# Row-norm statistics moved from VectorE to ScalarE's second results, six expert numbers to a register, more staging buffers

### What does this kernel compute?

```python
h = layernorm(x)                                   # 8192 rows of 128
x_inner, z = split(h @ W_in.T)                     # 256 each
xc = silu(causal_conv4(x_inner))
delta, B, C = split(xc @ W_x.T)                    # 256, 16, 16
delta = softplus(delta @ W_dt.T + b_dt)
state = exp(delta * A) * state + B * xc            # 16 states x 256 channels, scan over 256 steps
y = (sum(state * C) + xc * D) * silu(z)
x = x + layernorm(y @ W_out.T)                     # norm 1 of the change
f = layernorm(x)                                   # norm 2 of the change
scores = softmax(f @ router_w.T + router_bias); top 4 of 32, weights divided by their sum
moe = sum over the 4 picks of weight * down(silu(gate f) * up f)
x = x + layernorm(moe + sdown(silu(sgate f) * sup f))
```

### Which lines change?

- The statistics of both norms inside the scan: the batch-norm instructions of VectorE go. ScalarE copies the rows with their sum as a second result, then squares them with the mean as bias and the sum of squares as a second result. For norm 1 the copy out of PSUM, one instruction before, is cut in four; for norm 2 the copy writes to a buffer that is free, and its output isn't used.
- The expert numbers of six tiles lie in one register instead of four: 60 registers instead of 88. The 22 of the first part are loaded one at a time in units 12 and 13 of the scan, the others one at a time ahead of a group, where before they came 22 at a time.
- Units 9 to 15 are staged in seven buffers of their own, which the shared expert uses later. Units 9 to 13 are loaded at the end of the scan, 14 right behind, 15 at group 10; before, two buffers took turns, at every sixth group.
- The second pair of PSUM banks for the gate and up products is taken from step 17 on, before from step 20.

```diff
-ONE_PRODUCT = 20
+ONE_PRODUCT = 17
 EPS = 1e-5
-FIELD, FIELD_BITS = 7, 5
+FIELDS, HALF, FIELD_BITS = 6, 3, 5
+REGISTERS = [-(-n // FIELDS) for n in PART_TILES]
+FIRST_REGISTER = [sum(REGISTERS[:q]) for q in range(NPART)]
+NUMBERS_AT = (12, 13)
...
+            s_late = [msem(f"s_late{i}") for i in range(UNITS - SCATTERED_IN_SCAN)]
+            late_stage = [hsb[i // HST][:, i % HST, :].rearrange("p (j d) -> p j d", d=DM)
+                          for i in range(UNITS - SCATTERED_IN_SCAN)]
+
+            def stage_of(v):
+
+                return stage[v % 2][:] if v < SCATTERED_IN_SCAN else late_stage[v - SCATTERED_IN_SCAN]
...
+            def load_stage(eng, v):
+                eng.wait_ge(s_stx, 16 * (v + 1))
+                if v >= SCATTERED_IN_SCAN:
+                    eng.dma_start(stage_of(v), unit_rows(xn2_dram, v)).then_inc(s_late[v - SCATTERED_IN_SCAN], 16)
+                    return
+                if v >= 2:
+                    eng.wait_ge(*scattered(v - 2))
+                eng.dma_start(stage_of(v), unit_rows(xn2_dram, v)).then_inc(s_st[v % 2], 16)
...
+                for v in range(SCATTERED_IN_SCAN, last - 1):
+                    load_stage(sp, v)
...
+                load_stage(sp, last - 1)
...
-                    for v in range(SCATTERED_IN_SCAN, UNITS):
-                        if g == 5 + 6 * (v - SCATTERED_IN_SCAN):
-                            sp.wait_ge(s_stx, 16 * (v + 1))
-                            load_stage(sp, v)
+                    if g == 10:
+                        load_stage(sp, last)
...
+                def numbers(q, first, end):
+
+                    most = (NE - 1) * sum(1 << FIELD_BITS * i for i in range(HALF))
+                    at = FIRST_REGISTER[q]
+                    end = min(end, REGISTERS[q])
+                    if first >= end:
+                        return
+                    values = nc.values_load_multi_w_load_instructions(
+                        te_dram[at + first:at + end].unsqueeze(0), engines=[mybir.EngineType.PE], min_val=0,
+                        max_val=most | most << 16, skip_runtime_bounds_check_because="its six numbers are minima with NE - 1")[1]
+                    for n, value in zip(range(first, end), values):
+                        packed[q, n] = value
+
+                def column(g, j, width):
+
+                    q = part_of_group(g)
+                    n = (g - FIRST_GROUP[q]) * GT + j
+                    value, i = packed[q, n // FIELDS], n % FIELDS
+                    low = FIELD_BITS * (i % HALF) + 16 * (i // HALF)
+                    shift = low - width.bit_length() + 1
+                    if shift > 0:
+                        return value >> shift & (NE - 1) * width
+                    return (value & NE - 1 << low) << -shift
...
+                def early_numbers(u, i):
+
+                    if u in NUMBERS_AT:
+                        if i == 0:
+                            pe.wait_ge(s_teo, 16)
+                        n = NUMBERS_AT.index(u) * 11 + i
+                        numbers(0, n, n + 1)
...
                     times_d(u, 1)
                     sum_states(u, 1)
+                    early_numbers(u, 1)
                     project_z(u + 1, 0)
...
-                def experts(first, end):
-
-                    most = (NE - 1) * sum(1 << FIELD + FIELD_BITS * j for j in range(GT))
-                    return zip(range(first, end), nc.values_load_multi_w_load_instructions(
-                        te_dram[first:end].unsqueeze(0), engines=[mybir.EngineType.PE], min_val=0,
-                        max_val=most, skip_runtime_bounds_check_because="its four numbers are minima with NE - 1")[1])
-
-                def column(packed, j, width):
-
-                    shift = FIELD + FIELD_BITS * j - width.bit_length() + 1
-                    moved = packed >> shift if shift > 0 else packed << -shift
-                    return moved & (NE - 1) * width
...
-                QG = ALL_GROUPS // 4
+                    for n in numbers_used(g):
+                        packed.pop((part_of_group(g), n))
+
                 last, last_part = UNITS - 1, NPART - 1
-                pe.wait_ge(s_teo, 16 * last_part)
-                es = dict(experts(0, QG))
                 sum_states(last, 13)
-                es.update(experts(QG, 2 * QG))
                 sum_states(last, 14)
                 sum_states(last, 15)
                 transposed2(last - 1)
                 tokens_T(0)
                 out_proj(last)
+                pe.wait_ge(s_teo, 16 * last_part)
                 pe.wait_ge(s_ew, 64)
                 for g in range(ALL_GROUPS):
-                    if g == QG:
+                    numbers(1, g, g + 1)
+                    if g == FIRST_GROUP[2] - 20:
                         pe.wait_ge(s_teo, 16 * NPART)
-                    if g in (QG, 2 * QG):
-                        es.update(experts(g + QG, g + 2 * QG))
-                    gate_up(g, es[g])
+                    if g >= FIRST_GROUP[2] - 20:
+                        numbers(2, g - FIRST_GROUP[2] + 20, g - FIRST_GROUP[2] + 21)
+                    gate_up(g)
...
-                def rstd(mv, ln, rs, ng, s_mv, s_ln, s_rs, s_ng, u):
-
-                    if not has(u):
-                        return
-                    act.wait_ge(s_mv, u + 1)
-                    act.activation(ln[:], mv[:, :, 1], ACT.Ln, bias=eps[:]).then_inc(s_ln, 1)
-                    act.activation(ng[:], mv[:, :, 0], ACT.Copy, scale=-1.0).then_inc(s_ng, 1)
+                def spread(src, unused, sums, sq, ln, rs, ng, s_sums, s_sq, s_ln, s_rs, s_ng, u):
+
+                    act.wait_ge(s_sums, u + 1)
+                    act.activation(ng[:], sums[:], ACT.Copy, scale=-1.0 / DM).then_inc(s_ng, 1)
+                    act.wait_ge(s_ng, u + 1)
+                    for j in range(TPU):
+                        t = act.activation(unused[:, j, :], src(j), ACT.Square, bias=ng[:, j:j + 1], accum_out=sq[:, j:j + 1])
+                    t.then_inc(s_sq, 1)
+                    act.wait_ge(s_sq, u + 1)
+                    act.activation(ln[:], sq[:], ACT.Ln, bias=eps[:], scale=1.0 / DM).then_inc(s_ln, 1)
                     act.wait_ge(s_ln, u + 1)
                     act.activation(rs[:], ln[:], ACT.Exp, scale=-0.5).then_inc(s_rs, 1)
+
+                def out_moments(b):
+                    if not has(b):
+                        return
+                    if b > 0:
+                        act.wait_ge(s_mnm, b)
+                        act.wait_ge(s_res, b)
+                    spread(lambda j: raw[:, j, :], mo, msum, msq, mln, mrs, mng, s_raw, s_msq, s_mln, s_mrs, s_mng, b)
+
+                def x2_moments(b):
+                    if not has(b):
+                        return
+                    act.wait_ge(s_res, b + 1)
+                    if b > 0:
+                        act.wait_ge(s_nnm, b)
+                        act.wait_ge(s_stx, 16 * b)
+                        act.wait_ge(s_T2, b)
+                    for j in range(TPU):
+                        t = act.activation(xn2[:, j, :], X2[:, b * TPU + j, :], ACT.Copy, accum_out=nsum[:, j:j + 1])
+                    t.then_inc(s_nsum, 1)
+                    spread(lambda j: X2[:, b * TPU + j, :], xn2, nsum, nsq, nln, nrs, nng,
+                           s_nsum, s_nsq, s_nln, s_nrs, s_nng, b)
...
-                        act.wait_ge(s_mmv, b)
                         act.wait_ge(s_mo, b)
-                    act.activation(raw[:].rearrange("p j d -> p (j d)"), PB[:], ACT.Copy).then_inc(s_raw, 1)
+                    for j in range(TPU):
+                        t = act.activation(raw[:, j, :], PB[:, j * P:(j + 1) * P], ACT.Copy, accum_out=msum[:, j:j + 1])
+                    t.then_inc(s_raw, 1)
...
-                    rstd(nmv, nln, nrs, nng, s_nmv, s_nln, s_nrs, s_nng, u - 2)
+                    x2_moments(u - 2)
                     x_norm(u + 2)
...
-                    rstd(mmv, mln, mrs, mng, s_mmv, s_mln, s_mrs, s_mng, u - 1)
+                    out_moments(u - 1)
                     decays(u + 1, 1)
...
-                def moments(src, st, mv, s_st, s_mv, u):
-                    for j in range(TPU):
-                        t = dve.bn_stats(st[:, j, :], src(j))
-                    t.then_inc(s_st, 1)
-                    dve.wait_ge(s_st, u + 1)
-                    for j in range(TPU):
-                        t = dve.bn_aggr(mv[:, j, :], st[:, j, :])
-                    t.then_inc(s_mv, 1)
...
-                def out_moments(b):
-                    if not has(b):
-                        return
-                    dve.wait_ge(s_raw, b + 1)
-                    if b > 0:
-                        dve.wait_ge(s_mng, b)
-                    moments(lambda j: raw[:, j, :], mst, mmv, s_mst, s_mmv, b)
-
-                def x2_moments(b):
-                    if not has(b):
-                        return
-                    dve.wait_ge(s_res, b + 1)
-                    if b > 0:
```

(91 more changed lines are left out.)

6 lines of the change are left out of this document (1 added, 5 removed).

### What did one profiled run look like?

How to read it: one execution, slowest core, us unless ns; L and a number is a source line. 1 busy time by engine, 2 the same in 40 slices (tenths; PEclk the granted TensorE clock), 3 DMA queues, 4 the chain that set the end, 5 groups by cost and what they waited for, 6 DMA issues and landing times.

```text
span 1642.5 us, 19957 instructions
## 1 busy us (share of the span) xinstructions
PE 1427.1 (87%) x5560; PEld 814.6 (50%) x5560; DVE 1319.0 (80%) x1927; ACT 872.5 (53%) x1583; POOL 1170.8 (71%) x764
## 2 busy tenths in 40 slices
PE   5988988998998979989889877669899799999993
PEld 2433434434444334434334323348789699966652
DVE  7999999999999999999999999924543255566664
ACT  5647747757757547576576444334354344424343
POOL 1667667667667558999889859974557767777775
PEclk9999999999999899999999979979999899999996
DMA  6232332432422314332223212566757577633332
GB/s 197 104 126 80 133 113 93 135 111 92 136 111 93 116 60 157 130 115 81 101 92 107 101 49 93 173 202 174 208 169 211 161 192 207 182 95 97 91 102 74
DMA packets 172538, 207.80 MB, mean 127 GB/s; under 512 B 17684, under 2 KB 137236, under 8 KB 163732
## 3 DMA queue, kind: packets, MB, share of 16 engines
q1 hardware_dynamic: 154036, 169.28, 32.7%
q0 software_dynamic: 16384, 33.59, 7.0%
q10 hardware_dynamic: 2016, 3.67, 0.8%
HBM read 129.40 MB, written 77.07 MB: 126 GB/s over the span
## 4 chain that ended last, share of the span: by engine, by line
PE 27%; POOL 25%; issue 23%; ACT 13%; DVE 10%; SPq 1%; DMA 0%; POOLq 0%; DVEq 0%; ACTq 0%
POOL rows L1391 9%; POOL ARENA L1321 9%; ACT ARENA L1116 6%; PE RB L907 5%; PE Y L714 5%; POOL xs_scratch L136 5%; DVE RB L1445 4%; PE RB L931 4%; PE PAB L907 3%; PE PAB L645 2%; DVE ARENA L1451 2%; PE Y L898 2%; PE Y L920 2%; PE PAB L655 1%; PE RB L695 1%
## 5 line engine op out<-in xcount | busy, mean ns | idle before, releaser
L1321 POOL TENSOR_TENSOR ARENA<-ARENA 128x2048 f32<-128x2048 f32 x128 | 580.3, 4534 | 205.9 <-DVE ARENA L1451 204.6
L1451 DVE TENSOR_TENSOR_SCAN ARENA<-ARENA,RB 128x1024 f32<-128x1024 f32 x256 | 585.4, 2287 | 9.3 <-DVE RB L1445 0.5
L714 PE MATMUL Y<-ARENA,idf 128*128 128x512 f32 x1024 | 501.3, 613 | 24.9 <-issue 12.9
L1116 ACT ACTIVATE ARENA<-dl,Aneg 128x510 f32<-128x510 f32 x512 | 337.3, 709 | 230.3 <-DVE ARENA L1451 229.4
L136 POOL DMA_INDIRECT xs_scratch<-stage,IDX x256 | 250.9, 980 | 112.2 <-issue 68.7
L1391 POOL DMA_INDIRECT rows<-ys_scratch,IDX x256 | 246.1, 962 | 90.6 <-issue 81.5
L1445 DVE TENSOR_TENSOR RB<-xc,RB 128x1024 f32<-128x1024 f32 x256 | 309.5, 1209 | 0.7 <-PE RB L695 0.7
L714 PEld LDWEIGHTS Y<-ARENA,idf 128*128 128x128 f32 x1024 | 197.4, 196 | 205.8 <-issue 163.5
L695 PE MATMUL RB<-bcs,selb 96*128 96x512 bf16 x512 | 159.5, 394 | 112.9 <-DVE ARENA L1451 109.2
L695 PEld LDWEIGHTS RB<-bcs,selb 96*128 96x128 bf16 x512 | 40.5, 99 | 287.0 <-DVE ARENA L1451 194.3
L645 PE MATMUL PAB<-xnT,wcomb 128*128 128x512 f32 x256 | 123.5, 607 | 2.2 <-DVE wcomb L1664 2.2
(11 more groups left out here) (171 smaller groups left out, 1920.3 us busy)
## 6 DMA issues: line engine op xcount, KB each, us to landing
ARENA<-c_scratch SPq DMA_DIRECT2D x64, 1024.0 KB, 4.8
xs_scratch<-zrow SPq DMA_DIRECT2D x88, 256.0 KB, 6.5
xg<-xs_scratch SPq DMA_DIRECT2D x88, 256.0 KB, 4.0
ys_scratch<-yo SPq DMA_DIRECT2D x88, 256.0 KB
xn_scratch<-xn SPq DMA_DIRECT2D x16, 256.0 KB, 2.6
xn2T_scratch<-xn2T SPq DMA_DIRECT2D x16, 256.0 KB
stage<-xn_scratch SPq DMA_DIRECT2D x16, 256.0 KB, 3.6
xs_scratch<-stage,IDX POOLq DMA_INDIRECT x256, 2.3
```

Source lines behind the costliest of these rows:

```text
L714: t = pe.matmul(Y[h][:], idf[:], state[k % H_RING][:, i * UT:(i + 1) * UT], start=False, stop=p == NPAIR - 1 and i == NP2 - 1)
L1116: t = act.activation(a[:, i, :, 1:SEQ], dl[:, u % 2, h, :, 1:SEQ], ACT.Exp, scale=Aneg[:, h, n:n + 1])
L1321: pool.tensor_tensor(state_pair[p % (H_RING // NH)], state_pair[p % (H_RING // NH)], Cq[n % CQ_RING][:, at_c:at_c + CW].unsqueeze(1).to_br ...
L1451: dve.tensor_tensor_scan(state[k % H_RING], decay[k % A_RING], RB[k % 2][:], 0.0, ALU.mult, ALU.add).then_inc(s_scan, 1)
```

### How long did it take before?

| | before |
|---|---|
| median of the runs, us | 1644.45 |
| the profiled execution, us | 1644.36 |
| its span, us | 1642.5 |
| PE, DVE, ACT, POOL busy over the span | 87%, 80%, 53%, 71% |
| scan instruction, x256 (DVE) | 2287 ns |
| multiply ahead of it, x256 (DVE) | 1209 ns |
| BATCH_NORM_AGGREGATE (DVE), from 960 to 1140 us | 157 ns |
| decay exponential, x512 (ACT) | 709 ns |
| state times C, x128 (POOL) | 4534 ns |

### What did the forecast say?

The prediction took VectorE as the scan's limit and GpSimd as busy without a pause behind it. Gains of 23 (scan), 14 (register loads) and 10 us (staging) made 47 us, so 1597 us, between 1568 and 1626.

### What happened to the run time?

Run time stayed within half a per cent, up by 0.49%.

| | before | after |
|---|---|---|
| median, us (8 runs each) | 1643.26 | 1650.36 |
| range, us | 1640.54 to 1645.59 | 1648.38 to 1654.39 |
| ratio of after to before, 95% interval | | 1.0049 [1.0036, 1.0062] |
| span of the profiled execution, us | 1642.5 | 1651.2 |
| start of the last scan instruction, us | 1057.6 | 1070.2 |

The scan stage lost 12.6 us, where 23 us were to be won, and the rest won 3.9 us, where 24 us were to be won. By the starts of the scan instructions, the first ten units together took 622.7 us instead of 624.4, and units 10 to 14, which all scatter, 352.0 instead of 337.0.

What follows compares the result with a forecast made beforehand.

Steps and rivals of the forecast that it cites:

- 23 us were to be won: Scan: seven units at 3 us and six at 1 us, some 27 us, less 4 us for register loads.
- 24 us were to be won: Behind the scan: net gain of about 14 us from register loads plus 10 us from staging loads.
- VectorE is the limit of the scan, and 3.5 us of work per unit leave it: Scan: VectorE busy 59.73 of 61 us; 3.5 us of statistics leave, with a wait about 4 us per unit.
- A stall of 1 to 2 us per unit behind the second norm's statistics: Scan, ScalarE: x2_moments adds 4 to 5 us between decays of chunks 9 and 10, stalling 1 to 2 us per unit.
- About 1 us of gain in the units that scatter: Scan units that scatter: GpSimd is busy 55.72 of 61 us, which leaves about 1 us of gain.
- The 4 us counted for the 22 register loads in the scan: Scan, TensorE: 22 register loads now put there cost 4 us of the scan's gain.
- The register loads: 14 us net: Behind the scan, TensorE: bursts of 12.9 and 13.2 us; 60 loads instead of 88, 38 singly, net gain about 14 us.
- Staging: 10 us: Behind the scan, GpSimd: 42.6 us wait for staging loads goes; 10 us counted, as only two gathers can run ahead.
- A term that was put at nothing: Behind the scan: the prediction listed no cost for ScalarE's statistics of the last two units.
- The prediction's way to the slower side: Small ScalarE pieces 0.3 us or more longer, stalls every chunk row, single register loads 1.5 us: near 1655 us; slower 0.06.

### Why was the prediction wrong?

**The main cause.** The change put the second norm's statistics on ScalarE at a place of its order where it has no slack, and VectorE, the limit of the scan, waits for what ScalarE makes next. With both norms put back on VectorE and the rest of the change kept, the kernel took 1631.9 us; with only the second norm put back, 1629.4; with the change, 1650.4. With the same statistics on ScalarE moved four chunks earlier, where it waits for the scans anyway, it took 1626.5 us. So 24 us hang on the place and not on the work. By the profiled spans it is 30.9 us (the profiled execution with the move was the fastest of its four), and 26.2 of them lie in the scan, whose last instruction starts at 1070.2 us with the change and at 1044.0 us with the move.

**A second wait, of the same kind, lies in the units that scatter.** There GpSimd waits for ScalarE's result for the first norm with its large product of state and C standing behind. With that one small instruction of GpSimd put behind the large product, on top of the move above, the kernel took 1601.6 us, 18 to 25 us less. So with both waits out of the way the change comes close to the 1597 us that were forecast. How much of these 18 to 25 us the kernel before would have won too was not run.

**VectorE is the limit of the scan, and 3.5 us of work per unit leave it.** Right. In a unit without scatters the scans' spacing lost 1.9 us at the first norm's place and 1.2 us at the second's, 3.1 in all; "about 4 us" was a little high.

**A stall of 1 to 2 us per unit behind the second norm's statistics.** This step failed, in size and in what waits. The block of statistics is shorter than the 4 to 5 us assumed, 3.7 us, and still the stall was longer. The prediction looked at the decays of chunk 10 only. The first thing that VectorE needs from behind the statistics is the copy of the B and C rows out of PSUM, which came 3.2 us later. VectorE waited 2.3 to 3.1 us for it in eleven units, in unit 6 2.7 us, and that took nearly all of the 3.1 us won. With the copy put first the kernel got no faster (1656.9 us): the wait moved to the second softplus, TensorE waited 2.1 and 1.1 us for ScalarE, and VectorE 3.1 us for TensorE. So that other order, between the same late silus and the second softplus, cost the same 3 us.

**About 1 us of gain in the units that scatter.** Wrong in sign: they went from between 62.0 and 64.2 us to between 65.3 and 67.3 us. Units 10 to 14 together lost 15.0 us, which is more than all that the scan lost. The step took GpSimd's 55.72 of 61 busy us for a floor and did not ask what the change makes GpSimd wait for. Its product for the first norm waits 3.3 to 4.6 us for ScalarE in these units, where before it was 1.4. The state product stands behind it, and TensorE waits 3.5 to 3.9 us for that, where before it was 1.0 to 2.2. With the two moves named above these units took 59.8 to 61.6 us. The 4 us counted for the 22 register loads in the scan did not show: the two units that hold them took 65.4 and 67.1 us, the two ahead of them 67.3 and 65.3.

**The register loads: 14 us net.** The bursts went as foreseen: TensorE's "issue" waits between 1180 and 1310 us fell from 13.2 to 0.9 us, and the 12.9 us at the end of the scan are gone. Missed was what comes up behind them: TensorE now waits 16.2 us in one piece ahead of group 0. VectorE's first product of gate and up started 39.5 us after the last scan, where before the change it was 36.8, so at that place nothing was won. Weights are a part of it: five staging loads of the same change hold SyncE's queue for 8.3 us ahead of the last expert weights. With the weights issued first, the wait was 11.4 us and the kernel took 1647.7 us. What the other 11.4 us wait for stays open.

**Staging: 10 us.** Not shown by any run alone, and the bound that the prediction named itself did hold. It said that only two gathers can run ahead of the first addition, at a fixed group. The first gather did start 13 us earlier (1279 instead of 1292 us), but the third has to wait for that addition, and GpSimd stood 29.8 us there, before 7.8. With both norms on VectorE, all the rest of the change won 12 us, and 14.5 us of the time behind the scan (584.9 to 570.4), where 24 were forecast for the register loads and the staging.

**A term that was put at nothing.** The statistics of the last two units stand in ScalarE's order behind the scan too. From the last scan to the end the change takes 581.0 us, 570.4 with both norms on VectorE, and 576.3 in the run with the earlier place in the scan, whose order behind the scan is that of the change. So they cost some 6 to 11 us there. From VectorE's first to its 21st product of gate and up it is 93.6 us with the change and 87.2 with both norms on VectorE.

**The sum.** 47 us were forecast to be won and 7 were lost. The prediction's way to the slower side ends at 1655 us, near the 1650.4 measured, but by another way, so that nearness is luck: a second result over 0.3 us longer and single register loads of 1.5 us did not happen. The pieces take 0.27 to 0.39 us, their reads 0.19 to 0.21 us, partly covered. The slower time came from two waits on results that ScalarE now gives later.

### What carries over to other kernels?

Before work is moved to an engine with idle time, find where in its fixed order the idle time lies, and what the first result behind the new work is and who waits for it, including tiny instructions of a third engine that stand ahead of large ones. Where the limiting engine waits for the end of a row of an engine's work, that engine's idle share (here 26% of a unit) is worth nothing, while a few instructions earlier the same work can be free: here the two places were 24 us apart. When a wait is taken away, look for the next one that ends at the same instruction; weights, staging and stores in one queue are in one order too.

### What did the runs show of the hardware?

- A ScalarE instruction with a second result is followed by an ACTIVATION_READ_ACCUMULATOR of 0.19 to 0.21 us. A copy of 128x128 numbers with its read starts every 0.29 to 0.30 us (492.32, 492.62, 492.91), so the two overlap in part; the whole statistics of norm 2 for one unit (eight such pairs and three small instructions) took 3.7 us.
- TensorE stood 12.9 us at a burst of 22 register loads from DRAM, and next to nothing when they lay singly between groups: after the change the "issue" waits in 1180 to 1310 us are 0.9 us in all, against 13.2. In the scan, units 12 and 13 with 11 loads each took 65.4 and 67.1 us, units 10 and 11 without any 67.3 and 65.3.
- A pause of a few us in a busy TensorE cost more time behind it: after one of 3.86 us (change, unit 10) the granted clock was 0.50 and four matmuls took 3.78 us instead of 1.88. After one of 2.15 us in the kernel before they took 3.78 us as well.
